# GpSimd's products for the next chunk moved ahead of the gated sum, with a new order of the first transfers and of VectorE's constants

## The edit

In GpSimd's chunk loop, both products for chunk c+1 stand ahead of the sum of chunk c that waits for `t2`. They stood behind it: `xdt` after `yg`, and `xw` at the chunk's end. In the first transfers, the first block's rows go ahead of the constants on one queue, and on the other the z weights go third, not first. VectorE's cast of `sel` and the sign of `a_neg` move from before the first norm's output to behind the first block's first products, the wait on the other constants moves behind that norm's output, and TensorE's wait on `consts_ready` moves to where the constants are first read. After the last block's chunks, VectorE splits the shared weights and norms a block before it finishes the last chunk but one, and not after it.

```diff
@@ block.sync
+            sp.dma_start(xa[:, 0:CH, :], x_d[:, 0:CH, :]).then_inc(s_x, 16)
             sp.dma_start(cs[:], cst).then_inc(s_cs, 16)
-            sp.dma_start(xa[:, 0:CH, :], x_d[:, 0:CH, :]).then_inc(s_x, 16)
@@ block.tensor
             pe.wait_ge(s_win, 48)
-            pe.wait_ge(consts_ready, 1)
             pe.wait_ge(hst_ready, 2)
...
                     if c == 2:
+                        if i == 0:
+                            pe.wait_ge(consts_ready, 1)
                         pe.wait_ge(parts_ready, i + 1)
@@ block.vector
             norm(0, 0)
             dve.wait_ge(s_cs, 16)
-            dve.wait_ge(s_sel, 16)
-            dve.wait_ge(pool_init, 2)
-            dve.tensor_copy(sel_b[0:3 * NH, :, :].rearrange("p h m -> p (h m)"), sel_f).then_inc(dve_init, 1)
             dve.tensor_copy(ident_b[:], ident).then_inc(dve_init, 1)
...
-            dve.wait_ge(aneg_ready, 1)
-            dve.tensor_scalar(a_neg[:], a_neg[:], -1.0, None, ALU.mult).then_inc(dve_init, 1)
...
-            dve.wait_ge(dve_init, 14)
-            dve.memset(st3[:, 0:1], 0.0).then_inc(consts_ready, 1)
             norm_out(0)
+            dve.wait_ge(dve_init, 12)
...
             take_ct(0, 0)
+            dve.wait_ge(s_sel, 16)
+            dve.wait_ge(pool_init, 2)
+            dve.tensor_copy(sel_b[0:3 * NH, :, :].rearrange("p h m -> p (h m)"), sel_f).then_inc(dve_init, 1)
+            dve.wait_ge(aneg_ready, 1)
+            dve.tensor_scalar(a_neg[:], a_neg[:], -1.0, None, ALU.mult).then_inc(dve_init, 1)
+            dve.wait_ge(dve_init, 14)
+            dve.memset(st3[:, 0:1], 0.0).then_inc(consts_ready, 1)
...
+                if i == NB - 1:
+                    dve.wait_ge(wsh_hi, 1)
+                    dve.tensor_tensor(wsh[:, 1], w12_sh[:], wsh[:, 0].bitcast(F32), ALU.subtract).then_inc(wsh_lo, 1)
+                    normed(1)
+                    low(0)
                 finish_b(i, CH - 2)
...
-            dve.wait_ge(wsh_hi, 1)
-            dve.tensor_tensor(wsh[:, 1], w12_sh[:], wsh[:, 0].bitcast(F32), ALU.subtract).then_inc(wsh_lo, 1)
-            normed(1)
-            low(0)
             low_y(NB - 1, CH - 1)
@@ block.scalar
-            act.dma_start(z_w, win_d[:, :, 0:DI]).then_inc(s_win, 16)
             act.dma_start(win_s[:], win_d[:, :, DI:DI + XBD + P]).then_inc(s_win, 16)
             act.dma_start(c_w, win_d[:, :, DI + XBD + P:]).then_inc(s_win, 16)
+            act.dma_start(z_w, win_d[:, :, 0:DI]).then_inc(s_win, 16)
@@ block.gpsimd
                     if c >= 2:
                         finish(c - 2)
+                    if c < CH - 1:
+                        steps(c + 1)
                     pool.wait_ge(dx_ready, i * 4 + c + 1)
                     pool.wait_ge(t2_done, i * 4 + c + 1)
                     pc.link(pool.tensor_tensor(dx[:], t2[:], dx[:], ALU.add))
...
                     pool.tensor_tensor(yg[:], dx[:], sz[:, c, :], ALU.mult).then_inc(yg_ready, 1)
-                    if c < CH - 1:
-                        decayed(c + 1)
-                    else:
+                    if c == CH - 1:
                         finish(c - 1)
                     pool.wait_ge(ssq_ready, i * 4 + c + 1)
                     pc.link(pool.tensor_scalar(rr[:, 1:2], rr[:, 0:1], 1.0 / DI, EPS, ALU.mult, ALU.add))
                     pool.tensor_tensor(rr[:, 3:4], rr[:, 1:2], nhalf[:, 0:1], ALU.pow).then_inc(rr_ready, 1)
-                    if c < CH - 1:
-                        weighted(c + 1)
```

More of the change, by code:

```diff
@@ L978, in low_y, with low @@
                                   ALU.subtract).then_inc(ynl_ready, 1)
+            def low(n):
+                for k in range(KD):
+                    dve.wait_ge(fhi_ready, 2 * n + k + 1)
+                    dve.tensor_tensor(fr[RO[n]][:, 1, k, :], TT[n % 2][k][:, :], fr[RO[n]][:, 0, k, :].bitcast(F32),
+                                      ALU.subtract).then_inc(flo_ready, 1)
             for i in range(NB):
```

## The program it belongs to

```python
x = x + layernorm(mamba_and_mlp(layernorm(x)))     # first part
x = x + layernorm(moe_and_shared(layernorm(x)))    # second part

# inside mamba_and_mlp, hs = layernorm(x, w, b):
z, xb, B, C, dt = split(hs @ W_in)                 # 512, 128, 128, 512, 8 columns
dt = softplus(dt + dt_bias); dA = exp(dt * A)      # A = -exp(A_log), 8 heads
state = state * dA + (dt * x) B                    # token by token, 64 x 64 per head
y = state . C + D * x
yg = y * silu(z)
yn = yg * rsqrt(mean(yg * yg) + eps) * norm_w
out = yn @ W_out + gelu(hs @ fc1 + b1) @ fc2 + b2 + x
```

## Baseline

| | before |
|---|---|
| median of 3 runs | 972.75 us (969.81 to 973.72) |
| profiled execution | 977.22 us, span 975.1 us |
| mean granted TensorE clock | 0.959 |
| TensorE busy | 884.3 us (91%) |
| VectorE busy | 631.5 us (65%) |
| GpSimd busy | 560.4 us (57%) |
| ScalarE busy | 418.8 us (43%) |

### One profiled run, no edit

How to read it: one execution, slowest core, us unless ns; L and a number is a source line. 1 busy time by engine, 2 the same in 40 slices (tenths; PEclk the granted TensorE clock), 3 DMA queues, 4 the chain that set the end, 5 groups by cost and what they waited for, 6 DMA issues and landing times.

```text
span 975.1 us, 14730 instructions
## 1 busy us (share of the span) xinstructions
PE 884.3 (91%) x4944; PEld 697.1 (71%) x4953; DVE 631.5 (65%) x1369; ACT 418.8 (43%) x844; POOL 560.4 (57%) x704
## 2 busy tenths in 40 slices
PE   2889989989989989999999998899979999999970
PEld 1668768868868868867867867678857777777760
DVE  4986866866876875875875885888523333232486
ACT  1752652652652552553552552561113333333265
POOL 2377387387387387387387267302347777777243
PEclk9999999999999998999998998999999999999995
DMA  7000100100100100100000041151423223233576
GB/s 250 1 1 1 44 1 1 44 1 1 44 1 1 44 1 1 44 0 2 1 1 1 1 129 46 66 146 44 160 73 102 102 102 103 102 102 102 200 250 203
DMA packets 42072, 61.42 MB, mean 63 GB/s; under 512 B 4807, under 2 KB 32295, under 8 KB 41759
## 3 DMA queue, kind: packets, MB, share of 16 engines
q1 hardware_dynamic: 32123, 37.22, 11.8%
q0 software_dynamic: 7056, 19.28, 6.1%
q10 hardware_dynamic: 2836, 4.18, 1.4%
HBM read 37.60 MB, written 23.07 MB: 62 GB/s over the span
## 4 chain that ended last, share of the span: by engine, by line
PE 69%; DVE 18%; POOL 5%; issue 3%; ACT 2%; DMA 1%; SPq 0%; DVEq 0%; POOLq 0%; ACTq 0%
PE W L787 9%; PE Y L645 6%; PE W L495 4%; PE W L497 4%; PE W L496 4%; PE Y L840 3%; PE O L840 3%; PE X L488 3%; PE O L732 2%; PE X L632 2%; PE Y L732 2%; PE W L461 2%; DVE g_lo L1068 2%; PE I L756 2%; DVE mid L1046 2%
## 5 line engine op out<-in xcount | busy, mean ns | idle before, releaser
L787 PE MATMUL W<-w_s,he_sh 128*128 x300 | 101.4, 460 | 1.7 <-ACT he_sh L1535 1.7
L1711 POOL DMA_INDIRECT xl<-normed_x,gidx x75 | 73.7, 982 | 31.6 <-issue 21.0
L1046 DVE TENSOR_TENSOR_SCAN mid<-X,ident 128x512 f32<-128x512 f32 x64 | 77.6, 1220 | 19.3 <-PE X L612 17.6
L1725 POOL DMA_INDIRECT routed_y<-ob,sidx x72 | 71.2, 988 | 28.9 <-issue 19.2
L1281 DVE TENSOR_TENSOR he_sh<-he_sh,W 128x176 f32<-128x176 f32 x74 | 25.0, 338 | 89.5 <-ACT he_sh L1526 85.9
L495 PE MATMUL W<-split_h,split_w 128*128 128x512 f32 x176 | 80.8, 459 | 0.9 <-DVE partsT L1038 0.2
L645 PEld LDWEIGHTS Y<-xdt,M 128*128 128x128 f32 x512 | 71.7, 224 | 12.6 <-issue 9.1
L645 PE MATMUL Y<-xdt,M 128*128 128x128 f32 (+1 forms) x512 | 75.5, 310 | 0.1
L1674 POOL TENSOR_TENSOR dx<-t,dx 128x512 f32<-128x512 f32 x32 | 41.4, 1293 | 59.2 <-DVE t L1093 59.2
L1526 ACT ACTIVATE he_sh<-W 128x176 f32<-128x176 f32 x74 | 23.5, 317 | 117.2 <-PE W L787 117.2
L787 PEld LDWEIGHTS W<-w_s,he_sh 128*128 128x128 f32 x300 | 56.6, 190 | 22.2 <-issue 2.4
(11 more groups left out here) (317 smaller groups left out, 2744.6 us busy)
## 6 DMA issues: line engine op xcount, KB each, us to landing
yl<-routed_y SPq DMA_DIRECT2D x32, 256.0 KB, 3.5
xa<-x SPq DMA_DIRECT2D x8, 512.0 KB, 4.0
w_s<-w SPq DMA_DIRECT2D x1, 2816.0 KB, 9.7
mixed_x<-xa SPq DMA_DIRECT2D x5, 512.0 KB, 2.9
xa_rest<-mixed_x SPq DMA_DIRECT2D x5, 512.0 KB, 6.5
shared_y<-yst SPq DMA_DIRECT2D x10, 256.0 KB, 2.1
sl<-shared_y SPq DMA_DIRECT2D x20, 128.0 KB, 3.9
out<-xa_rest SPq DMA_DIRECT2D x20, 128.0 KB, 3.0
```

Of the source, the lines that this page charges most:

```text
L787: mm = pe.matmul(bk[:, 0:w], xT[:, k, :], w12_s[:, k, cols], start=(k == 0), stop=(k == KD - 1))
L1046: dve.tensor_tensor_scan(L[:, h, :], X[(h + 1) % 2][:, :], ident4[:, :, :].rearrange("p c t -> p (c t)"), 0.0, ALU.mult, ALU.add).then_inc ...
L1711: pool.indirect_dma_start(xl[:, n % XL, :], None, xn_dram, column(gidx, min(n, SJ - 1))).then_inc(s_g[n % XL], 16)
L1725: pool.indirect_dma_start(yr_dram, column(sidx, n), ob[:, n % 4, :], None).then_inc(s_sc[n % 4], 16)
```

## Forecast, written ahead of the run

TensorE was taken to set the pace in the first part, regularly waiting for GpSimd's xw. Removing 50 us, giving back 16 and gaining 2 at the end made -36 us, so 937 us; range 918 to 956 us.

## Timing with the edit

The edit saved 3.3% of the run time.

| | before | after |
|---|---|---|
| median | 973.24 us (4 runs, 969.81 to 975.01) | 940.85 us (4 runs, 939.38 to 943.03) |
| ratio, 95% interval | | 0.9673 (0.9638 to 0.9708) |
| span of the profiled execution | 975.1 us | 940.0 us |
| mean granted TensorE clock | 0.959 | 0.98 |

The kernel is 3.3% faster. Of the page after: the busy lines of part 1, and the shares of the chain that ended last by engine (part 4).

The account below looks back on a forecast made before the run.

Parts of the forecast that it names:

- The wait and the clock: TensorE's wait for the second chunk's xw, about 3.5 us, plus slower running after it: 6.2 us a block, 50 us removed.
- the clock's part: TensorE's lost work at granted clock 0.69 in the 9 us around the xw wait: 2.8 us a block.
- What came back: Later chunks' products delay the gated sum, norm and transposes: 2 us a block at the fourth chunk's transposes, 16 us in all.
- The start: Moving VectorE's constants gains about nothing, as they were done 0.91 us before GpSimd's scales released the first norm.
- The end: At the end of the first part, transposes waited 2.1 us for a norm that now comes earlier: 2 us gained.

## Review

### Why the prediction was right on the loop, and wrong on the start and the end

**The cause of the gain.** With nothing but GpSimd's two products moved ahead of the gated sum, the kernel took 943.98 us where the kernel before took 975.67 us on the same chip, a ratio of 0.967, as the whole change has (0.9673). In each block GpSimd used to sit idle for 2.79 us before the first chunk's sum, and then made the second chunk's xw behind the sum, the gating and the norm's power, while TensorE waited 3.46 us for it. The order of an in-order list was the loss, not GpSimd's load: its busy time in the loop hardly changed (347.0 us before, 349.5 after).

**The wait and the clock: right, the clock's part too large.** The prediction was 28 us of waits and 22 us of lost clock over eight blocks. The waits for xw were 28.0 us and all of them went. TensorE's busy time in the loop fell by 18.0 us (522.7 to 504.7), at a granted clock of 0.96 before and 1.00 after. The term that was too large is the clock's: the 22 us are eight times the 2.8 us of a single block. For that block the 2.8 us were about right, as TensorE's busy time from its wait to the next was 70.9 us before and is 68.2 us now. But blocks lost unlike amounts. In the 5 us behind the wait the mean clock was 0.50 in six blocks (as at 365.8 us) and 0.66 in the other two (218.5 and 440.3 us), and the two blocks behind 0.66 took 69.6 and 69.5 us of busy time, only 1.4 us more than now.

**What came back: the size near, the reason half right.** I expected 2 us a block at the fourth chunk's transposes, 16 us in all, as products ahead of the sum in chunks without idle time would delay the rest. After the change the transposes wait 1.04 us in the fourth chunk and 0.45 us in the second, 11.9 us in all. So the step that missed is the price by chunk: the fourth chunk's transposes were put at twice what they cost, and the second chunk's at nothing.

With the products put back behind the sum for the third and fourth chunk, the fourth chunk's wait did go, but the third chunk's xw came 0.65 us late, and a block was 69.4 us long against 69.8. So only 0.4 us of the 1.5 us a block hang on that order. The second chunk's 0.45 us stayed: behind the first chunk's sum come the gating, ScalarE's sum of squares, GpSimd's power and ScalarE's scaling, each waiting for the one before, and TensorE is at the transposes 0.45 us ahead of them.

Whether GpSimd has idle time depends on the order, too. The kernel before had 3.65 us ahead of the second chunk's sum in block 4, which the prediction held to be none; it ended with a result that TensorE made late, behind its own wait, and it is gone after the change. In its place GpSimd now waits 0.84 us for ScalarE's sum of squares in each of three chunks, 20.2 us in the loop, where xdt was made before. With the old order for the third and fourth chunk it waits before the sum instead (0.83 and 0.60 us in block 4). So each order leaves idle a time that the other fills; one product in each of the two places was not tried.

**The start: wrong.** I held that it gains about nothing, because VectorE had finished its constants before GpSimd's scales were ready. True, but GpSimd's scales start from the statistics, and these from the landing of the first rows, which I did not put in the sum. The rows landed at 6.07 us, not 8.53, and the first transpose ran at 14.37 us, not 17.15. With the constants ahead of them on the queue again they landed at 7.81 us and the transpose ran at 16.14. Of the lead of 2.8 us 1.9 us are left at the first product with the state.

**The end: the wrong sign.** I counted 2 us of gain from the norm that comes earlier. That wait of 2.1 us went, yet in the profiles the time from the last product with the state to the end rose by 1.9 us, and with the two products alone, without the earlier norm, by 0.8 us. Two waits of TensorE took the place of the one that went: the last transposes wait 2.93 us, where they waited 1.35 us, and the last block's fourth chunk has its new wait of 1.01 us here. All waits together rose by 0.5 us. The larger part is the clock: up to the same place, some 50 us on, TensorE was busy 44.7 us in place of 43.4 us with the same 265 matmuls. Stretches of the end, first two before, then two after (busy times of PE, PEld, DVE, ACT, POOL; PEclk):

```profile
621.80:627.00 5.20, 5.17 (x27) 4.63 (x28) 4.26 (x9) 3.66 (x5) 0.00 (x0) 0.72 0.52 181
...
633.00:640.00 7.00, 5.70 (x36) 4.20 (x36) 7.00 (x18) 4.35 (x9) 1.32 (x2) 1.00 0.43 150
```

```profile
584.50:590.00 5.50, 5.44 (x28) 4.80 (x29) 4.39 (x11) 3.93 (x7) 0.00 (x0) 0.69 0.44 155
...
596.00:602.00 6.00, 4.59 (x22) 3.06 (x21) 5.99 (x16) 2.62 (x5) 1.59 (x3) 0.73 0.47 158
```

The second low stretch is new; why it came is open. It stood in a second kernel with the same order at the end too: with the constants ahead of the first rows again the clock fell to 0.68 at this place, and the time to the end was 368.0 us. With the products put back for the third and fourth chunk neither low stretch came, TensorE was busy 41.6 us for these matmuls, and the time to the end was 4.0 us shorter than after the whole change.

The timeline after shows why the last transposes wait longer:

```profile
580.44 1.61 DVE L1121 TENSOR_TENSOR wsh<-w_sh,wsh 128x1424 fp32r<-128x1424 f32 x1
580.61 1.49 POOL L1598 TENSOR_SCALAR r<-mv 128x1 f32<-128x1 f32 x1 [0.54 <-DVE mv L967]
...
582.86 0.20 POOL L1688 TENSOR_SCALAR rr<-rr 128x1 f32<-128x1 f32 x1
...
584.56 0.66 PE L469 MATMUL W<-cs,ygn 128*128 128x128 f32 x4 [2.93 <-ACT ygn L1470]
```

VectorE's split of the shared weights now runs beside a small step of GpSimd, which took 1.49 us where the same step took 0.19 us before. It took 1.49 us in all three kernels that were profiled with the split in this place, and 0.19 us with the products alone, where the split had its old place and the last transposes waited 1.53 us. The norm's power stands behind that step in GpSimd's list, so the last transposes wait for it. The moved work thus traded one wait of TensorE for another. The step of the prediction that failed is that the earlier norm costs nothing on GpSimd. Why the small step takes 1.49 us beside the split was not tried apart.

**The sum.** Foreseen were -50 + 16 - 2 = -36 us. The profiles give -28.0 of waits for xw, about -18 of clock and about +11 of new waits in the loop (together -35.1), -1.9 at the start and +1.9 at the end, so -35.1; the medians differ by 32.4 us, as the profiled execution before was slower than its median. The total came near partly by luck, because errors cancelled: the clock was 4 us too high and the give-back 5 us too high, and the start's unforeseen gain made up for the end's missing one.

### What to carry to other kernels

In an engine's in-order list, put work whose inputs are ready ahead of a step that waits, where the engine sits idle before that step (here 2.79 us, for 2.1 us of products); read the idle time beside the gated instruction, and add up whether the moved work fits. A wait of TensorE is worth more than its length when the granted clock is low behind it (here 3.46 us of wait, and 1.4 or 2.8 us of busy time more): take the second part from TensorE's busy time over several blocks, not from the clock of one, because blocks behind equal waits lost unlike amounts (69.5 and 70.9 us busy behind 3.46 us). Once the regular wait is gone, look at each place where the engine with the moved work still waits: filling one such time can leave another one empty (here 2.79 us before the sum fell to 0.15, and 0.84 us before the power came), and then the order only changes which item is late.

### What the runs showed of the hardware that I had not expected

In a kernel with only the second chunk's xw made ahead of the norm's power, TensorE waited about 2.70 us for it in each block. Behind six of these eight waits the granted clock fell (0.50 to 0.69 over the next 5 us), and behind two it stayed at 1.00, in the same run. That kernel took between 959.89 and 967.73 us in four runs, with a mean granted clock of 0.972 in the two faster and 0.963 in the two slower. Behind the waits of 3.45 to 3.74 us of the kernel before, the clock fell in all eight blocks (0.50 or 0.66 over the next 5 us), and the waits of about 1.04 us of the kernel after left the clock of whole blocks at 1.00. The length of one wait did not settle it, though: at the end, behind a wait of 1.26 us, the clock was 0.65 over 4.5 us in the kernel after, and behind the same wait of 1.25 us in the kernel before it was 1.00. And a GpSimd instruction on one column took 1.49 us in place of 0.19 us beside a VectorE subtraction of 128x1424 elements that took 1.61 us.
